# Second expert layer: residual rows, gate and token number scattered into slot order, and each block's rows scattered to the output

**Trace summary.** One profiled execution on the slowest core, in us unless ns is written; L12 is line 12 of the kernel. 1 busy time (PEld: TensorE's weight loads), 2 busy tenths in 40 slices (PEclk: granted clock), 3 DMA queues, 4 the chain that ended last, 5 costly groups with the idle time before them and its releaser, 6 DMA issues.

```text
span 2518.8 us, 36659 instructions
## 1 busy us (share of the span) xinstructions
PE 1982.3 (79%) x13300; PEld 1523.1 (60%) x13300; DVE 1369.4 (54%) x2728; ACT 752.6 (30%) x1581; POOL 794.0 (32%) x719
## 2 busy tenths in 40 slices
PE   3968888899446998989986669557789999793991
PEld 2734655466336767767765557523668888683771
DVE  5587567755697737648367655711575124661101
ACT  2442222200543535345255343300240001220110
POOL 3650002100474446647344143330204310501002
PEclk9989999999768999999998889578799999895996
DMA  6210000021600000100000040278302100014553
GB/s 186 81 39 26 13 13 25 8 84 44 232 13 7 7 26 20 31 9 20 20 14 1 18 119 1 88 262 353 100 8 81 44 20 1 1 52 149 200 194 135
DMA packets 84320, 172.68 MB, mean 69 GB/s; under 512 B 20049, under 2 KB 50161, under 8 KB 80075
## 3 DMA queue, kind: packets, MB, share of 16 engines
q1 hardware_dynamic: 69211, 131.88, 15.6%
q0 software_dynamic: 12800, 32.85, 4.3%
q10 hardware_dynamic: 2160, 5.90, 0.6%
HBM read 134.61 MB, written 37.38 MB: 68 GB/s over the span
## 4 chain that ended last, share of the span: by engine, by line
PE 54%; DVE 24%; DMA 6%; issue 5%; ACT 5%; SPq 2%; POOL 2%; DVEq 1%; POOLq 0%; ACTq 0%
PE bank L627 13%; PE bank L628 13%; PE bank L629 13%; PE bank L623 9%; PE bank L712 3%; DVE WK L1807 3%; DVE WK L1623 3%; DVE WK L1813 2%; DVE R2t L1774 2%; DVE R1t L1831 2%; DVE WK L1835 2%; DMA WK<-in_L_ffn_wo_dram 2%; DMA R1t<-scr_xm 2%; PE bank L656 1%; ACT WK L1209 1%
## 5 line engine op out<-in xcount | busy, mean ns | idle before, releaser
L1478 POOL TENSOR_TENSOR WK<-WK 125x250 f32<-125x250 f32 x225 | 173.5, 771 | 295.0 <-DVE WK L1813 281.3
L627 PE MATMUL bank<-WK 125*128 125x250 f16 x800 | 228.9, 286 | 12.2 <-issue 12.2
L628 PE MATMUL bank<-WK 125*128 125x250 f16 x800 | 227.3, 284 | 0.0
L629 PE MATMUL bank<-WK 125*128 125x250 f16 x800 | 226.7, 283 | 0.0
L1481 POOL TENSOR_TENSOR WK<-WK 125x1250 f16<-125x1250 f32 x50 | 143.1, 2862 | 70.2 <-ACT WK L1192 70.2
L1704 DVE TENSOR_SCALAR CTt<-CTt 125x125 f16 x416 | 124.5, 299 | 56.6 <-issue 36.1
L1705 DVE TENSOR_SCALAR R1t<-CTt,MISC 125x500 f16 x416 | 152.0, 365 | 0.0
L1807 DVE SCALAR_TENSOR_TENSOR WK<-WK,MISC 125x1250 f32<-125x1250 f32 x50 | 116.6, 2332 | 54.3 <-ACT WK L1209 54.2
L627 PE MATMUL bank<-CTt,RTt 128*125 128x384 f16 x360 | 120.6, 335 | 28.3 <-DVE RTt L1621 28.3
L1079 ACT ACTIVATE WK<-bank 125x512 f16<-125x512 f32 (+2 forms) x172 | 86.6, 572 | 172.8 <-PE bank L629 158.1
L1217 ACT ACTIVATE WK<-WK,MISC 125x250 f32<-125x250 f32 x250 | 104.0, 491 | 92.3 <-DVE WK L1807 92.3
(11 more groups left out here) (367 smaller groups left out, 5599.9 us busy)
## 6 DMA issues: line engine op xcount, KB each, us to landing
CTt<-in_L_ffn_W_dram POOLq DMA_DIRECT2D x16, 1152.0 KB, 9.8
WK<-in_L_ffn_wi_dram SPq DMA_DIRECT2D x12, 1152.0 KB, 11.3
WK<-in_L_ffn_wo_dram SPq DMA_DIRECT2D x12, 1152.0 KB, 13.8
R1t<-in_L_gnn_W_dram SPq DMA_DIRECT2D x64, 128.0 KB, 2.3
WK<-in_L_mix_W_qkv_dram SPq DMA_DIRECT2D x18, 384.0 KB, 3.5
scr_in<-CTt SPq DMA_DIRECT2D x1, 6912.0 KB, 29.5
WK<-in_L_mix_w_qkv_dram SPq DMA_DIRECT2D x18, 384.0 KB, 3.1
CTt<-in_L_gnn_W_dram SPq DMA_DIRECT2D x4, 1536.0 KB, 10.7
```

What stands on the lines that cost most here:

```text
L627: nc.tensor.matmul(o, lhsT[0], rhs[0], start=first, stop=False)
L628: nc.tensor.matmul(o, lhsT[0], rhs[1], start=False, stop=False)
L629: return nc.tensor.matmul(o, lhsT[1], rhs[0], start=False, stop=last)
L1478: do(g.tensor_tensor(S, U[0:TP, 0, :] if t == 1 else S, U[0:TP, t, :], ALU.add), sem("P_sums") if t == t0 + HT - 1 else None)
```

**Old kernel.**

| what | value |
|---|---|
| median of 3 runs | 2525.51 us (2522.39 to 2528.26) |
| profiled execution, own time | 2520.54 us |
| its span | 2518.8 us |
| PE / DVE / ACT / POOL busy | 79% / 54% / 30% / 32% |
| granted TensorE clock, mean | 0.891 |
| 2322 to 2467 us: PE busy, clock | 136.20 of 145.00 us, 0.97 |
| 2467 to 2519 us: PE busy, DMA share, rate | 0.00 us, 0.46, 155 GB/s |

**Task.**

```python
logits = x @ Wg
probs = jax.nn.softmax(logits, axis=-1)
gate = jnp.max(probs, axis=-1)
expert_idx = jnp.argmax(probs, axis=-1)
h = jax.nn.silu(jnp.einsum('td,edf->etf', x, W1) + b1[:, None, :])
y = jnp.einsum('etf,efd->etd', h, W2) + b2[:, None, :]
combine = jax.nn.one_hot(expert_idx, e, dtype=x.dtype) * gate[:, None]
out = jnp.einsum('te,etd->td', combine, y)
...
x = x + _L1_ffn_ref(_layernorm(x, axis=-1)[None], L1_ffn_Wg, ...)[0]
```

**Change tried.** The residual rows (R1) and a pair of token number and gate are scattered into slot order, to `scr_res1` and `scr_meta1`, by twenty more indirect DMAs. SyncE loads both for each block, into single buffers. VectorE adds the bias, and then computes `oB * gate + res`. GpSimd scatters `oB` by token number straight to the output; slots without a row have token number 1e9, which the bounds check drops. The gather, the ten adds and the ten stores at the end are gone. GpSimd now loads an expert's weights in the same loop. Zero filling covers the whole of `scr_res1` (2304 rows) in place of 896 rows of `scr_out1`. Some semaphores are merged.

```diff
-        scr_out1 = nc.dram_tensor("scr_out1", (MAXB * BLK, D), F32).ap()
+        scr_res1 = nc.dram_tensor("scr_res1", ((MAXB + 1) * BLK, D), F32).ap()
+        scr_meta1 = nc.dram_tensor("scr_meta1", ((MAXB + 1) * BLK, 2), F32).ap()
...
-            for a, rows_ in ((scr_in, SLOTS), (scr_in1, (MAXB + 1) * BLK), (scr_out1[MINB * BLK:MAXB * BLK, :], (MAXB - MINB) * BLK)):
+            for a, rows_ in ((scr_in, SLOTS), (scr_in1, (MAXB + 1) * BLK), (scr_res1, (MAXB + 1) * BLK)):
...
# SyncE
+            sp.wait_ge(sem("zeros_set"), 2)
+            load(scr_meta1.rearrange("(p r) two -> p (r two)", p=128), no_token, "slots_zeroed")
             sp.wait_ge(sem("scattered1"), 16 * T)
             load(xb, scr_in1[0:BLK, :], "in_xb")
+            sp.wait_ge(sem("scattered2"), 32 * T)
+            load(meta_b, scr_meta1[0:BLK, :], "in_res")
+            load(res, scr_res1[0:BLK, :], "in_res")
             blocks = sp.value_load(first_i[0:1, E1:E1 + 1], min_val=E1, max_val=MAXB)
             with sp.Fori(1, blocks + 1) as b:
                 sp.wait_ge(sem("block_turned"), b)
                 sp.dma_start(xb, scr_in1[bass.ds(b * BLK, BLK), :]).then_inc(sem("in_xb"), 16)
-            for t in range(T):
-                sp.wait_ge(sem("out_rows"), t + 1)
-                sp.dma_start(out[t * TP:(t + 1) * TP, :], R1[0:TP, t, :]).then_inc(sem("out_stored"), 16)
-            sp.wait_ge(sem("out_stored"), 16 * T)
+                sp.wait_ge(sem("block_stored"), b * 16)
+                sp.dma_start(meta_b, scr_meta1[bass.ds(b * BLK, BLK), :]).then_inc(sem("in_res"), 16)
+                sp.dma_start(res, scr_res1[bass.ds(b * BLK, BLK), :]).then_inc(sem("in_res"), 16)
...
# ScalarE
-                    act.wait_ge(sem("block_out_emptied"), b + 2)
-                    act.dma_start(scr_out1[bass.ds(b * BLK, BLK), :], oB).then_inc(sem("block_stored"), 16)
...
# GpSimd, after the ten scatters to scr_in1
+            pool.wait_ge(sem("slots1"), 2)
+            pool.wait_ge(sem("slots_zeroed"), 64)
+            for t in range(T):
+                row_of = bass.IndirectOffsetOnAxis(ap=slot1[0:TP, t:t + 1], axis=0)
+                g.indirect_dma_start(scr_meta1, row_of, meta[0:TP, t, :], None, bounds_check=MAXB * BLK - 1, oob_is_err=False).then_inc(sem("scattered2"), 16)
+                g.indirect_dma_start(scr_res1, row_of, R1[0:TP, t, :], None, bounds_check=MAXB * BLK - 1, oob_is_err=False).then_inc(sem("scattered2"), 16)
...
+            for e in range(E1):
...
+                with pool.Fori(b0, b1_) as b:
+                    pool.wait_ge(sem("block_rows"), b + 1)
+                    g.tensor_tensor(tick[:, 1:2], tick[:, 0:1], tick[:, 0:1], ALU.add).then_inc(sem("ticks"), 1)
+                    g.indirect_dma_start(out, bass.IndirectOffsetOnAxis(ap=token_b[:, 0:1], axis=0), oB, None,
+                                         bounds_check=N - 1, oob_is_err=False).then_inc(sem("block_stored"), 16)
+                if e + 2 < E1:
+                    pool.dma_start(w1E[e % 2], kchunks(F1w[e + 2])).then_inc(sem(f"in_fe{e % 2}"), 16)
+                    pool.dma_start(w2E[e % 2], kchunks(F2w[e + 2])).then_inc(sem(f"in_fe{e % 2}"), 16)
...
-            for t in range(T):
-                g.indirect_dma_start(gath1[t], None, scr_out1, bass.IndirectOffsetOnAxis(ap=slot1[0:TP, t:t + 1], axis=0),
-                                     bounds_check=MAXB * BLK - 1, oob_is_err=False).then_inc(sem(f"gathered{t}"), 16)
+            pool.wait_ge(sem("block_stored"), blocks * 16)
...
# VectorE, in the block loop
                     v.wait_ge(sem("block_out"), b + 1)
-                    v.wait_ge(sem("block_stored"), b * 16 + 16)
+                    v.wait_ge(sem("in_res"), b * 32 + 32)
                     for i in range(2):
                         ins = V.tensor_tensor(oB[:, i * HALF:(i + 1) * HALF], PS[4 + i][:, 0:HALF], b2row[:, e, i * HALF:(i + 1) * HALF], ALU.add)
                     ins.then_inc(sem("block_out_emptied"), 1)
-            for t in range(T):
-                v.wait_ge(sem(f"gathered{t}"), 32)
-                do(V.scalar_tensor_tensor(R1[0:TP, t, :], gath1[t], lc[:, 3, t:t + 1], R1[0:TP, t, :], ALU.mult, ALU.add), sem("out_rows"))
+                    v.wait_ge(sem("ticks"), b + 1)
+                    v.wait_ge(sem("block_out_emptied"), b + 2)
+                    V.scalar_tensor_tensor(oB, oB, meta_b[:, 1:2], res, ALU.mult, ALU.add).then_inc(sem("block_rows"), 1)
```

More of the change, by code:

```diff
@@ L412, in build @@
         slot1 = WK[:, 9580:9590].bitcast(I32)
-        tick = wk(9592, 1)
-        gath1 = [R2[0:TP, t, :] for t in range(T)]
+        tick = wk(9592, 4)
+        res = wk(10000, 768)
+        meta = wk(10800, 20, "p (t two) -> p t two", t=T)
+        meta_i = WK[:, 10800:10820].bitcast(I32).rearrange("p (t two) -> p t two", t=T)
+        token_i = WK[:, 10820:10830].bitcast(I32)
+        meta_b = wk(10832, 2)
+        token_b = WK[:, 10832:10834].bitcast(I32)
+        no_token = wk(10840, 2 * (MAXB + 1))
         pieces = []
@@ L1331, in _ @@
                     copied("mk", t + 1)
-                act.wait_ge(sem("k_sums"), t + 1)
-                do(A(small[0:TP, t:t + 1], small[0:TP, t:t + 1], ACT.Sqrt), sem("k_norms"))
+                act.wait_ge(sem("row_sums"), t + 1)
+                do(A(small[0:TP, t:t + 1], small[0:TP, t:t + 1], ACT.Sqrt), sem("row_norms"))
             def on_normed(t):
@@ L1341, in _ @@
                     copied("mq", t + 1)
-                act.wait_ge(sem("q_sums"), t + 1)
-                do(A(small[0:TP, 10 + t:11 + t], small[0:TP, 10 + t:11 + t], ACT.Sqrt), sem("q_norms"))
+                act.wait_ge(sem("row_sums"), T + t + 1)
+                do(A(small[0:TP, 10 + t:11 + t], small[0:TP, 10 + t:11 + t], ACT.Sqrt), sem("row_norms"))
                 root(0, t)
@@ L1537, in _ @@
             do(g.iota(e1_i, [[0, T], [-1, E1]], base=E1, channel_multiplier=0), sem("iotas"))
+            do(g.iota(token_i, [[TP, T]], base=0, channel_multiplier=1), sem("iotas"))
+            do(g.memset(no_token, 1.0e9), sem("zeros_set"))
             do(g.memset(tick, 0.0))
@@ L1547, in _ @@
                                      bounds_check=MAXB * BLK - 1, oob_is_err=False).then_inc(sem("scattered1"), 16)
[L1548 to L1556, removed]
@@ L1557, in _ @@
-            blocks = pool.value_load(first_i[0:1, E1:E1 + 1], min_val=E1, max_val=MAXB)
-            pool.wait_ge(sem("block_stored"), blocks * 16 + 16)
-            do(g.tensor_tensor(tick, tick, tick, ALU.add))
-            do.settle()
-            for t in range(T):
-                g.indirect_dma_start(gath1[t], None, scr_out1, bass.IndirectOffsetOnAxis(ap=slot1[0:TP, t:t + 1], axis=0),
-                                     bounds_check=MAXB * BLK - 1, oob_is_err=False).then_inc(sem(f"gathered{t}"), 16)
+            pool.wait_ge(sem("slots1"), 2)
@@ new lines, in _ @@
+            pool.wait_ge(sem("slots_zeroed"), 64)
[3 more added lines that the diff above has]
+                g.indirect_dma_start(scr_res1, row_of, R1[0:TP, t, :], None, bounds_check=MAXB * BLK - 1, oob_is_err=False).then_inc(sem("scattered2"), 16)
+            do(g.tensor_tensor(tick[:, 1:2], tick[:, 0:1], tick[:, 0:1], ALU.add), sem("ticks"))
@@ new lines, in _ @@
+            do.settle()
+            pool.wait_ge(sem("blocks_known"), 1)
+            for e in range(E1):
+                b0 = pool.value_load(first_i[0:1, e:e + 1], min_val=e, max_val=MAXB - 1)
+                b1_ = pool.value_load(first_i[0:1, e + 1:e + 2], min_val=e + 1, max_val=MAXB)
+                with pool.Fori(b0, b1_) as b:
[6 more added lines that the diff above has]
+                    pool.dma_start(w2E[e % 2], kchunks(F2w[e + 2])).then_inc(sem(f"in_fe{e % 2}"), 16)
@@ L1566, in _ @@
+            blocks = pool.value_load(first_i[0:1, E1:E1 + 1], min_val=E1, max_val=MAXB)
+            pool.wait_ge(sem("block_stored"), blocks * 16)
+            g.tensor_tensor(tick[:, 2:3], tick[:, 0:1], tick[:, 0:1], ALU.add)
+            pool.wait_ge(sem("in_res"), blocks * 32 + 32)
+            g.tensor_tensor(tick[:, 3:4], tick[:, 0:1], tick[:, 0:1], ALU.add)
         @block.vector
@@ L2074, in _ @@
                     emptied(v, "mk", t, i)
-                do(V.tensor_tensor_reduce(sq_[0:TP, :], kk[0:TP, :], kk[0:TP, :], 1.0, 0.0, ALU.mult, ALU.add, small[0:TP, t:t + 1]), sem("k_sums"))
-                v.wait_ge(sem("k_norms"), t + 1)
+                do(V.tensor_tensor_reduce(sq_[0:TP, :], kk[0:TP, :], kk[0:TP, :], 1.0, 0.0, ALU.mult, ALU.add, small[0:TP, t:t + 1]), sem("row_sums"))
+                v.wait_ge(sem("row_norms"), t + 1)
                 do(V.tensor_scalar(small[0:TP, t:t + 1], small[0:TP, t:t + 1], 1e-12, None, ALU.max))
@@ L2100, in _ @@
                     emptied(v, "mq", t, i)
-                do(V.tensor_tensor_reduce(sq_[0:TP, :], qq[0:TP, :], qq[0:TP, :], 1.0, 0.0, ALU.mult, ALU.add, small[0:TP, 10 + t:11 + t]), sem("q_sums"))
-                v.wait_ge(sem("q_norms"), t + 1)
```

(6 more changed lines are left out.)

**Outcome.** New time over old: 1.0497, so slower.

| | before | after |
|---|---|---|
| median | 2526.89 us (4 runs) | 2652.49 us (4 runs, 2651.76 to 2654.55) |
| ratio to before | | 1.0497, 95% interval 1.0481 to 1.0514 |
| profiled execution's span | 2518.8 us | 2651.1 us |
| slots known (VectorE's cast), us of the span | 2290.1 | 2290.4 |
| first bias add | 2333.42 | 2356.25 |

The kernel became 125.6 us slower. The two traces agree to 0.3 us until the slots are known, so everything lies behind. The start costs 22.8 us (2356.25 - 2333.42), the fourteen turns from the first bias add to the last cost 150.0 us (282.8 in place of 132.7), and the tail gives back 40.6 us (12.1 in place of 52.6). Together that is 132.3 us, the difference of the two spans.

A forecast was written before the change was run, and what follows sets the result against it. The prediction took TensorE to bound the kernel, a block every 9.13 us, until the change closes a loop: plus 127 for turns, 20 for the start, 15 for weight loads, minus 40 for the tail, giving 2648 us, between 2600 and 2690.

The forecast's parts named there:

- The start: Before block 0's second product: twenty more scatters at 1.5 us each hold back block 1's `xb`, plus 20 us.
- The tail: Behind the last block: 52.6 us of gather, add and store become two adds, one scatter and drain, about 12, minus 40.
- The turn: Second expert layer's block loop: input load waiting for a scatter closes a loop, 18.6 us each, 14 times, plus 127 us.
- The weight loads: In the block loop: weight loads of six experts fall on the loop's transfers, plus 15 us, an estimate.
- The whole: Entire kernel: loop, start, weight loads and tail together make it plus 122 us slower, 2648 us.
- The larger zero fill: Long before the block loop: the larger zero fill should hide; no time was added for it.
- The strongest rival: Block loop: lone scatter lands like the plain store, input loads stay ahead, blocks keep 9.13 us; about 2505 us; faster 0.03.
- The middle case: Block loop: only the residual load, not `xb`, closes the loop; turn 13.4 us, about 2570 us, held unlikely.

**Why the prediction was right, and which of its terms were not.**

**What mattered.** The main cause of the slowdown is a wait: SyncE issues the load of the next block's input (`xb`) behind its wait for the scatter of an earlier block. Since TensorE needs that input before its second product, the product, both adds, the scatter and the load form one closed loop of about 18 us, where TensorE had kept a block every 9.13 us. With that load moved to ScalarE's queue, and nothing else changed, the kernel took 2539.0 us in place of 2652.5. With a wait for the plain store put at the same place of the kernel before, and no transfer added, 2526.2 us became 2616.4. Leaving the 384 KB load of residual rows out of the changed kernel gave back only 22 us (2630.6, one run). The prediction named this loop, and 2652.49 us fell into its range of 2600 to 2690, 4 us from its 2648.

**The turn, 18.6 us forecast, 17.9 measured.** The sum was nearly right by terms that offset each other. The scatter was given 6.0 us to landing, the least of ten that had been issued back to back; the fifteen lone ones took 3.0, median. GpSimd's hand-over was given 1.3 and took 0.73. Against that, two issues ahead of `xb` took 1.36 and not 0.8, `xb` 3.73 and not 3.1, as it shares the DMA engines with the residual load (without that load it took 3.1), and TensorE's part 6.6 and not 5.05. The last term was missed in kind: the prediction took TensorE's durations from a stage in which it hardly paused (0.3 us in front of the second product). In the loop it idled over 7 us in each turn; its granted clock over the stage was 0.75 against 0.99, and the second product took 4.8 to 6.4 us instead of 4.14, the six transposes 1.54 instead of 0.82.

**The weight loads, 15 us forecast, 26 to 32 measured.** Of the four terms of the whole sum this one was mis-sized most; the 15 us were called an estimate, and no row stood behind them. The loads of six experts are issued right behind a scatter and run beside the next `xb`, which then lands in about 8 us instead of 3.7. Without them the kernel took 2626.2 us, and the fourteen turns 250.4 us instead of 282.8. The Trainium skill has the rule for this ("DMA: Bandwidth & Descriptors", Issuing engines are not separate DMA queues): transfers started by any engine run on the same 16 DMA engines and interleave. These traces agree: `xb` goes out on SyncE's queue, the weights on GpSimd's, and `xb` still took twice as long.

**The start, 20 us forecast, 22.8 measured.** Twenty more scatters left GpSimd at 1.5 us each, the last at 2335.07, and SyncE could go on at 2343.24. So the scatters did hold back the second block's input, as forecast. The forecast left out that the first block's input would be late too: its load, issued at 2317.70 while the scatters were under way, landed in 8.7 us, against 3.3 in the kernel before, and TensorE's first transposes began at 2326.42 instead of 2319.16. With the second block's input moved to ScalarE's queue the start was still 15.5 us longer than before (58.8 us from the slots known to the first bias add, against 43.3). No run took these scatters away, so how the 22.8 us divide is not shown.

**The tail, 40 us back forecast, 40.6 measured.** From last bias add to end it is 12.1 us instead of 52.6. The gain is still there with the input load moved (12.4 us from the last add to the end), but it is a gain taken once against a loss taken in every block.

**The whole, plus 122 forecast, plus 125.6 measured** between the medians, 132.3 between the spans. That the forecast came within 4 us of the median is in part luck: without weight loads the turns cost 117.6 us and not 127, which hid more than half of what the weight loads cost above their 15, and the profiled execution of the kernel before ran 6 us below its median. The larger zero fill stayed hidden, as forecast: the last of its transfers landed after 45.9 us instead of 33.9, and both kernels know the slots at the same time, to 0.3 us.

**The roads not taken.** The strongest rival was that a lone scatter lands as fast as the plain store and the input loads stay ahead, so that blocks keep 9.13 us (about 2505 us). It did not happen even with the input load off the loop: there a turn fell to 9.9 us, now closed by the single buffer of residual rows, and to 14.2 to 16.4 us with weight loads. Its first condition nearly held: a lone scatter landed in 3.0 us, and the plain store in 3.1 before, median. The input loads fell behind all the same, since a short wait closes the loop as well as a long one. The middle case, a turn of 13.4 us closed by the residual load alone and a time of about 2570 us, used the same 6.0 us for the scatter; with the input load moved that loop is 9.9 us, and the kernel took 2539.0.

**What to carry to other kernels.**

In the changed kernel SyncE issued the three loads of a turn in the order of the program, all after the wait for the scatter (at 2444.27, 2444.69 and 2445.63, with the scatter issued at 2440.99), so a prefetch put behind a wait for a store is no longer a prefetch: ask of each wait in a load queue which later loads it holds back, and whether their results feed the store that it waits for. If so, add up the whole circle and compare it with the pace of the bounding engine, per turn. A tail that is moved into a loop is worth moving only if the start and the turns together pay less than the tail gives back. Here the tail gave 40.6 us and the start took 22.8, so each of the fourteen turns could have paid 1.3 us; it paid 10.7 (150.0 / 14). With the input load moved a turn still paid 2.8 (38.6 / 14), and that kernel was 12.8 us slower than the one before.

**What the runs showed of the hardware.**

- A scatter of one block, with no other scatter in flight, landed in 3.0 us (2.4 to 3.1); of ten issued back to back every one took 6.0 us or more. The Trainium skill ("DMA: Bandwidth & Descriptors", Anatomy of one DMA — SWDGE (gpsimd) path) has a fixed part of about 2.0 us and bytes at 436 GB/s for a DMA issued by GpSimd; an estimate from that page is 2.9 us for the 384 KB of a full block, and 2.6 us for the 83 rows that a block holds on average (1250 rows in 15 blocks). The measured 3.0 us is near both; how many bytes one scatter moved is not shown.
- TensorE's clock followed its pauses. Six f32 transposes took 0.82 us in the kernel before, where it was granted 0.99 of 2.4 GHz over the stage. In the changed kernel, after an idle time of 7.4 to 12.0 us, they took 1.54 us in every turn, nearly twice as long; in one such turn the granted clock was 0.50 there (2449.40 to 2450.80 us), the lower level of 1.2 GHz. It was 0.78 over the second product (2450.80 to 2455.60) and 1.00 over the first product of the next block right behind it (2455.70 to 2459.80), which ran its 36 matmuls in 4.18 us, as before. The Trainium skill ("TensorE: Matmul & The Clock Gate", What's actually happening) tells the same: throttled is the default, and activity releases it. The wait of this engine therefore cost more than its own length, in that turn about 1.65 us on top of it (1.33 + 5.28 for transposes and second product, against 0.82 + 4.14).
- Weight loads (two of 1152 KB) slowed a 384 KB transfer issued beside them: `xb` took 7.8 to 8.3 us instead of 3.7 in the changed kernel. In the kernel before with the wait added the plain store took 5.6 to 6.7 us instead of 2.3 in five of six cases.
